# A two-layer vision tower in fp32: projection biases as a contraction row, kept rows on GpSimd, and new queue orders

## The diff under test

Six things are done together.

1. The projection biases of the four attentions become row 96 of the first half of the projection weights (`pbias`, a load of its own), against a row of ones kept under the channels (`with_ones`). GpSimd's residual adds of stages A0, A1, A2 and A3 go, and VectorE adds the projection to `H` instead of `RB`. The broadcast row of biases has three entries instead of seven.
2. The unweighted normalised rows ("nh") of norms "a" and "c" are written by GpSimd instead of VectorE.
3. For scaled transposes (k in `GAINS`) ScalarE writes the whole value alone, and VectorE copies the upper part from it and subtracts; before, ScalarE wrote the upper part and VectorE the whole one, both from PSUM.
4. The gumbel weight moves from the hidden values (upper and lower part) to the sum of the second layer.
5. The position rows are a piece ahead of the patch rows, the patch rows of block 0 are added in two steps, and the lower part of `qkv0` is shared by GpSimd and VectorE.
6. All four lists and `IDLE` are given anew. `IDLE` now counts 70 in 31 places, before 66 in 27. VectorE now begins with ("cp", 0), ("qs", 0), ("c", 0), ("ql",), ("x", 0, 0), ("cs",); the lower part of the patch weights is made in "cs". TensorE makes the values "v" of attention 1 ahead of the scores, and runs ("s", "M", 1) ahead of ("h", "E0", 0, 0).

```diff
...
-BROWS = ["conv_b", "A0_bp", "A1_bp", "mlp_b2", "A2_bv", "A3_bp", "fc2_b"]
+BROWS = ["conv_b", "mlp_b2", "fc2_b"]
...
-IDLE = {
-    ("k", 0, 0): 6, ("T", 0, 1, 0): 3, ("T", 0, 1, 3): 3, ("k", 1, 0): 2, ("O", 0, 1): 2, ("x", 1, 1): 1,
-    ("v", 1, 0, 0): 1, ("v", 1, 0, 1): 1, ("s", "M", 0): 1, ("x", 3, 0): 1, ("gate", 0): 3, ("x", 3, 1): 7,
...
+IDLE = {('x', 0, 0): 1, ('k', 0, 0): 5, ('T', 0, 1, 0): 2, ('W', 0, 1, 1): 1, ('q', 1, 0): 4, ('O', 0, 1): 3, ('W', 1, 1, 2): 1, ('O', 1, 1): 2, ('s', 'M', 0): 2, ('x', 3, 0): 7, ('s', 'M', 1): 1, ('gate', 0): 1, ('gate', 1): 1, ('x', 4, 0): 1, ('s2', 0): 3, ('z2', 0): 2, ('x', 4, 1): 1, ('s2', 1): 4, ('x', 5, 1): 2, ('T', 3, 0, 2): 5, ('T', 3, 1, 1): 1, ('T', 3, 1, 3): 3, ('h', 'F', 0, 0): 2, ('O', 3, 1): 3, ('p', 3, 1): 3, ('h', 'F', 1, 0): 2, ('h', 'F', 1, 2): 1, ('h', 'V1', 1, 0): 2, ('h', 'V1', 1, 1): 2, ('h', 'V2', 1, 1): 1, ('s', 'V1', 1): 1}
...
                 for t in range(BTILES):
                     at = b * BLOCK + t * TILE
                     for k in range(2):
-                        last = mm(g[:, t, :], OT[:, k, at:at + TILE], w[:, k, 0:DIM], start=(k == 0), stop=(k == 1))
+                        n = HALF + 1 - k
+                        last = mm(g[:, t, :], with_ones[0:n, k, at:at + TILE], w[0:n, k, 0:DIM], start=(k == 0), stop=(k == 1))
...
+                if k in GAINS:
+                    gain, shift = GAINS[k][b]
                     for a in range(2):
-                        gain, shift = GAINS[k][b]
-                        A(whole[:, a, :], g[:, a, :], ACT.Identity, bias=gcol(shift, a), scale=gcol(gain, a)).then_inc(act_step, 1)
-                        act_steps[0] += 1
-                    act.wait_ge(act_step, act_steps[0])
+                        A(whole[:, a, :], g[:, a, :], ACT.Identity, bias=gcol(shift, a), scale=gcol(gain, a)).then_inc(xs_whole, 1)
+                    return
...
+            def patch_rows(b):
+
+                g = gslots(("c", b), TILE, BTILES)
+                lo = 0
+                if b == 0:
+                    lo = BTILES - 1
+                    dve.wait_ge(first_patches, 1)
+                    v.tensor_tensor(H[:, 0:lo, :], g[:, 0:lo, :], pos_sb[:, 0:lo, :], ALU.add).then_inc(dve_step, 1)
+                    steps[0] += 1
                 wait_full(dve, ("c", b))
-                out_of(("c", b), v.tensor_tensor(H[:, bt(b), :], gslots(("c", b), TILE, BTILES), pos_sb[:, bt(b), :], ALU.add))
+                at = slice(b * BTILES + lo, (b + 1) * BTILES)
+                out_of(("c", b), v.tensor_tensor(H[:, at, :], g[:, lo:BTILES, :], pos_sb[:, at, :], ALU.add))
...
+                for a, rows in ((0, slice(0, 128)), (1, slice(REST, 128))):
+                    if k in GAINS:
+                        dve.wait_ge(xs_whole, 2 * SCALED_X.index((k, b)) + a + 1)
+                        link(v.tensor_copy(upper[rows, a, :], whole[rows, a, :]))
+                    else:
+                        dve.wait_ge(xs_hi, 2 * PLAIN_X.index((k, b)) + a + 1)
+                    src = whole if k in GAINS else g
+                    v.tensor_tensor(lower if a == 0 else upper[0:REST, 1, :], src[rows, a, :], upper[rows, a, :].bitcast(F32),
+                                    ALU.subtract).then_inc(xs_lo, 1)
...
-                ins = v.tensor_tensor(Y[:, first:first + 2, :], g[:, 0:2, :], RB[:, first:first + 2, :], ALU.add)
+                ins = v.tensor_tensor(Y[:, first:first + 2, :], g[:, 0:2, :], H[:, first:first + 2, :], ALU.add)
...
                 if rnd in WIDTH:
                     wait_emptied(dve, ("h", rnd, b, i))
-                    j = BRANCH[rnd, b]
-                    v.tensor_scalar(hid[HID_AT[rnd, b]][0][:, 2 * i:2 * i + 2, :].rearrange("p u t -> p (u t)"), tmp,
-                                    gum[:, j:j + 1], None, ALU.mult).then_inc(hid_hi, 1)
+                    v.tensor_copy(hid[HID_AT[rnd, b]][0][:, 2 * i:2 * i + 2, :].rearrange("p u t -> p (u t)"), tmp).then_inc(hid_hi, 1)
                 dve.wait_ge(hid_hi, n + 1)
                 hi, lo = [p[:, 2 * i:2 * i + 2, :].rearrange("p u t -> p (u t)") for p in hid[HID_AT[rnd, b]]]
-                if (rnd, b) in BRANCH:
-                    j = BRANCH[rnd, b]
-                    v.scalar_tensor_tensor(out=lo, in0=tmp, scalar=gum[:, j:j + 1], in1=hi.bitcast(F32), op0=ALU.mult,
-                                           op1=ALU.subtract).then_inc(hid_lo, 1)
-                else:
-                    v.tensor_tensor(lo, tmp, hi.bitcast(F32), ALU.subtract).then_inc(hid_lo, 1)
+                v.tensor_tensor(lo, tmp, hi.bitcast(F32), ALU.subtract).then_inc(hid_lo, 1)
...
+                def weighted(dst, ps, rest):
+                    if (rnd, b) not in BRANCH:
+                        return v.tensor_tensor(dst, ps, rest, ALU.add)
+                    j = BRANCH[rnd, b]
+                    return v.scalar_tensor_tensor(out=dst, in0=ps, scalar=gum[0:TILE, j:j + 1], in1=rest, op0=ALU.mult,
+                                                  op1=ALU.add)
...
+            def keep_rows(norm, b):
+                pool.wait_ge(rstd, RSTD_NO[norm, b] + 2)
+                for t in range(b * BTILES, (b + 1) * BTILES):
+                    ins = g.tensor_scalar(H[:, t, :], Y[:, t, :], mv[:, t, 0:1], rs[:, 0, t:t + 1], ALU.subtract, ALU.mult)
+                ins.then_inc(kept, 1)
...
```

More of the change, by code:

```diff
@@ L178 @@
 SPLIT_X = [p[1:] for p in ORDER if p[0] == "x" and p[1] != X_OF[2]]
-BOTH_X = [x for x in SPLIT_X if x[0] in (1, 3, 5, 6)]
+SCALED_X = [x for x in SPLIT_X if x[0] in (1, 3, 5, 6)]
+PLAIN_X = [x for x in SPLIT_X if x[0] in (0, 2)]
 SPLIT_A = [0, 1, 3]
 CAST_NO = {("ws", r, i): 2 * r + i for r in range(len(ROUNDS)) for i in range(2)}
-IDLE = {
[5 rows of a table removed]
-}
+IDLE = {('x', 0, 0): 1, ('k', 0, 0): 5, ('T', 0, 1, 0): 2, ('W', 0, 1, 1): 1, ('q', 1, 0): 4, ('O', 0, 1): 3, ('W', 1, 1, 2): 1, ('O', 1, 1): 2, ('s', 'M', 0): 2, ('x', 3, 0): 7, ('s', 'M', 1): 1, ('gate', 0): 1, ('gate', 1): 1, ('x', 4, 0): 1, ('s2', 0): 3, ('z2', 0): 2, ('x', 4, 1): 1, ('s2', 1): 4, ('x', 5, 1): 2, ('T', 3, 0, 2): 5, ('T', 3, 1, 1): 1, ('T', 3, 1, 3): 3, ('h', 'F', 0, 0): 2, ('O', 3, 1): 3, ('p', 3, 1): 3, ('h', 'F', 1, 0): 2, ('h', 'F', 1, 2): 1, ('h', 'V1', 1, 0): 2, ('h', 'V1', 1, 1): 2, ('h', 'V2', 1, 1): 1, ('s', 'V1', 1): 1}
@@ L228 @@
 HIDDEN_NO, SECOND_NO, VALUES_NO = _numbered("h"), _numbered("s"), _numbered("v")
+READS_FIRST = {}
+for _p in ORDER:
+    if _p[0] in ("k", "q", "vt"):
+        READS_FIRST.setdefault(_p[1:], _p[0])
 NORMS = {"a": 2, "ln2": 1, "b": 1, "c": 2, "n2": 1, "d": 1}
@@ L233 @@
 _at = 0
-for _p in [p for p in VECTOR_ORDER if p[0] in ("n", "nh")]:
+for _p in [p for p in VECTOR_ORDER if p[0] == "n"]:
     _at += BTILES
@@ L252 @@
 RSTD_NO = {n: 2 * i for i, n in enumerate([_norm(p) for p in POOL_ORDER if _norm(p)])}
+KEPT_NO = {p[1:]: i for i, p in enumerate([p for p in POOL_ORDER if p[0] == "nh"])}
 PROJ_NO = {p: i for i, p in enumerate([p for p in ORDER if p[0] == "p"])}
@@ L284, in tower @@
         qkv_sb = {a: qkv_at[a % 2] for a in range(4)}
-        proj_sb = {a: sb(f"proj{a}_sb", [HALF, 2, DIM]) for a in range(4)}
-        proj3s_sb = sb("proj3s_sb", [HALF, 2, DIM])
+        proj_all = sb("proj_sb", [HALF + 1, 4, 2, DIM])
+        proj_sb = {a: proj_all[:, a, :, :] for a in range(4)}
+        proj3s_sb = sb("proj3s_sb", [HALF + 1, 2, DIM])
         raw = [sb("raw_w1", [128, 2, HIDDEN]), sb("raw_w2", [128, HK, DIM])]
@@ L321, in tower @@
         QT = sb("QT", [HALF, 2, TOKENS])
-        KT = sb("KT", [HALF, 2, TOKENS])
+        with_ones = sb("KT", [HALF + 1, 2, TOKENS])
+        KT = with_ones[0:HALF]
         OT = KT
@@ L399, in tower @@
         ones_set = sem("ones_set")
+        first_patches = sem("first_patches")
         conv_hi, conv_lo = sem("conv_hi"), sem("conv_lo")
         warm_set = sem("warm_set")
+        bias_row = sem("row_of_ones_set")
         kb_dve = sem("keys_spread_dve")
@@ L416, in tower @@
         normed = sem("normed")
+        kept = sem("normed_rows_kept")
         resid = sem("residual_ready")
@@ L500, in _ @@
             load("brows", brows_sb[:], brows.partition_broadcast(128))
-            load("proj0", proj_sb[0][:], proj0)
+            load("pbias", proj_all[HALF:HALF + 1, :, 0, :], pbias)
+            load("proj0", proj_sb[0][0:HALF, :, :], proj0)
             load("qkv1", qkv_sb[1][:], inw)
-            load("proj1", proj_sb[1][:], outw)
+            load("proj1", proj_sb[1][0:HALF, :, :], outw)
             load_raw(0, mw1)
@@ L508, in _ @@
             load("eb2", eb2_sb[:], eb2)
-            load("proj3", proj_sb[3][:], proj3)
+            load("proj3", proj_sb[3][0:HALF, :, :], proj3)
             load_raw(2, ew1[:, 0, :, :])
@@ L513, in _ @@
             load("qkv2", qkv_sb[2][:, :, 0:2 * DIM], qkv2)
-            load("proj2", proj_sb[2][:], proj2)
+            load("proj2", proj_sb[2][0:HALF, :, :], proj2)
             load_raw(4, ew1[:, 1, :, :])
@@ L587, in patches @@
```

(130 more changed lines are left out.)

53 lines of the change are left out of this document (19 added, 34 removed), and 94 rows, old and new, of tables (IDLE, ORDER, POOL_ORDER, SCALAR_ORDER).

## The computation

```python
def _ln(x, g, b):                      # _layernorm: the same without g and b
    m = mean(x); v = mean((x - m) ** 2)
    return (x - m) * rsqrt(v + 1e-5) * g + b

def _L0_attn_ref(x, w_qkv, b_qkv, w_proj, b_proj):   # 12 heads of 16, 36 tokens, 16 images
    q, k, v = split(x @ w_qkv + b_qkv)
    A = (q * HEAD_DIM ** -0.5) @ k.T
    numerator = 1.0 + A + 0.5 * A * A
    return (numerator / numerator.sum(-1)) @ v @ w_proj + b_proj

def _L0_ffn_ref(x, ...):
    ctx = softmax_attention(_ln(x, ln1_g, ln1_b) @ in_w.T + in_b)
    x = x + ctx @ out_w.T + out_b
    x = x + gelu(x @ mlp_w1 + mlp_b1) @ mlp_w2 + mlp_b2
    xm = _ln(x, ln2_g, ln2_b)
    comb = top-2 softmax gates of xm over 4 experts
    return x + sum(comb[e] * (gelu(xm @ exp_w1[e] + exp_b1[e]) @ exp_w2[e] + exp_b2[e]) for e in range(4))

h = patches(x) @ conv_w + conv_b + pos                   # [576 tokens, 192]
h = _layernorm(h + _L0_attn_ref(h, ...))                 # norm "a"
h = _layernorm(h + _L0_ffn_ref(h, ...))                  # norm "b"; attention 1, rounds M, E0..E3
h = _layernorm(h + _L1_attn_ref(h, Wq, bq, Wk, bk, Wv, bv))   # norm "c"; attention 2, one head
h = _layernorm(h + _L1_ffn_ref(h, gumbel_weights, ...))  # norm "d"; attention 3, rounds F, V1, V2
# in the last one the second half of the images sums three branches, branch i weighted by
# gumbel_weights[i], with 192, 96 and 64 channels kept
```

## The kernel as it stood

| | |
|---|---|
| time, median of three | 305.27 us (304.51 to 305.72) |
| profiled execution, time / span | 304.99 us / 303.1 us |
| TensorE matmul busy | 284.0 us (94%) |
| VectorE busy | 209.9 us (69%), 474 instructions |
| ScalarE busy | 167.8 us (55%), 332 instructions |
| GpSimd busy | 65.5 us (22%), 69 instructions |
| mean granted TensorE clock | 0.987 |
| the chain that ended last | TensorE 75%, VectorE 13%, issue 5%, ScalarE 5%, GpSimd 1% |

### One profiled run, no edit

One profiled execution on the slowest core, in us unless ns is written; L12 is line 12 of the kernel. 1 busy time (PEld: TensorE's weight loads), 2 busy tenths in 40 slices (PEclk: granted clock), 3 DMA queues, 4 the chain that ended last, 5 costly groups with the idle time before them and its releaser, 6 DMA issues.

```text
span 303.1 us, 6662 instructions
## 1 busy us (share of the span) xinstructions
PE 284.0 (94%) x2668; PEld 255.6 (84%) x2668; DVE 209.9 (69%) x474; ACT 167.8 (55%) x332; POOL 65.5 (22%) x69
## 2 busy tenths in 40 slices
PE   8799999989999999999999999989998999999991
PEld 5797987868788889999999999788887878898991
DVE  2594568788867495893624836748897998476985
ACT  1367874347877367374857550841476548716420
POOL 0365802150230210400000000304116045010401
PEclk9999999988999999999999999999999999999997
DMA  6990003000301103114030402202000000000001
GB/s 208 363 333 1 2 3 107 0 0 2 117 34 45 63 1 94 66 16 168 2 104 12 137 37 80 58 4 58 2 0 2 0 2 1 2 2 0 2 26 32
DMA packets 6926, 16.59 MB, mean 55 GB/s; under 512 B 1165, under 2 KB 3889, under 8 KB 6897
## 3 DMA queue, kind: packets, MB, share of 16 engines
q1 hardware_dynamic: 5840, 15.05, 15.3%
q10 hardware_dynamic: 1056, 1.13, 1.4%
HBM read 15.29 MB, written 0.88 MB: 53 GB/s over the span
## 4 chain that ended last, share of the span: by engine, by line
PE 75%; DVE 13%; issue 5%; ACT 5%; POOL 1%; POOLq 0%; DVEq 0%; ACTq 0%
PE R L555 7%; PE R L556 6%; PE R L557 6%; PE G L562 5%; PE G L566 4%; PE G L564 4%; PE G L563 4%; PE G L565 4%; PE R L714 4%; PE R L680 4%; PE G L650 4%; PE G L630 3%; PE G L662 2%; PE G L544 2%; PE R L695 2%
## 5 line engine op out<-in xcount | busy, mean ns | idle before, releaser
L1015 ACT ACTIVATE hid_tmp<-G,hcols_sb 128x288 f32<-128x288 f32 x84 | 37.1, 494 | 33.6 <-PE G L566 25.1
L555 PE MATMUL R<-w_parts,hid_hi 128*96 128x192 f32 x216 | 54.7, 253 | 0.1
L556 PE MATMUL R<-w_parts,hid_hi 128*96 128x192 f32 x216 | 54.4, 252 | 0.0
L557 PE MATMUL R<-w_parts,hid_lo 128*96 128x192 f32 x216 | 54.3, 252 | 0.0
L1525 POOL TENSOR_TENSOR rs<-shifted_var,mhalf 96x2 f32<-96x2 f32 (+2 forms) x24 | 17.6, 733 | 149.0 <-DVE shifted_var L1143 148.9
L1296 DVE TENSOR_TENSOR hid_lo<-hid_tmp,hid_hi 128x576 fp32r<-128x576 f32 x33 | 25.1, 771 | 16.8 <-ACT hid_hi L1027 16.8
L555 PEld LDWEIGHTS R<-w_parts,hid_hi 128*96 128x96 f32 x216 | 34.8, 161 | 0.7 <-issue 0.7
L557 PEld LDWEIGHTS R<-w_parts,hid_lo 128*96 128x96 f32 x216 | 34.9, 162 | 0.0
L556 PEld LDWEIGHTS R<-w_parts,hid_hi 128*96 128x96 f32 x216 | 34.9, 162 | 0.0
L1027 ACT ACTIVATE hid_hi<-hid_tmp 128x576 fp32r<-128x576 f32 x33 | 22.6, 685 | 3.1 <-PE R L557 2.1
L1302 DVE TENSOR_TENSOR w_parts<-raw_w,w_parts 128x768 fp32r<-128x768 f32 (+1 forms) x24 | 19.8, 851 | 5.9 <-ACT w_parts L1044 5.8
(11 more groups left out here) (181 smaller groups left out, 716.7 us busy)
## 6 DMA issues: line engine op xcount, KB each, us to landing
raw_w<-in_ew SPq DMA_DIRECT2D x4, 768.0 KB, 4.3
raw_w<-in_ew SPq DMA_DIRECT2D x4, 576.0 KB, 4.6
keys<-in_x SPq DMA_DIRECT2D x3, 288.0 KB, 5.2
keys<-in_x SPq DMA_DIRECT2D x1, 864.0 KB, 10.5
raw_w<-in_mw SPq DMA_DIRECT2D x1, 768.0 KB, 14.8
raw_w<-in_fw SPq DMA_DIRECT2D x1, 768.0 KB, 4.7
brows_sb<-in_brows SPq DMA_DIRECT2D x1, 675.5 KB, 12.3
values<-in_conv_w ACTq DMA_DIRECT2D x2, 288.0 KB, 4.6
```

Of the source, the lines that this page charges most:

```text
L555: mm(o, w[0], m[0], start=start, stop=False)
L556: mm(o, w[0], m[1], start=False, stop=False)
L557: return mm(o, w[1], m[0], start=False, stop=stop)
L1015: out_of(turn, A(tmp[:, u, :], gbanks(turn, 128, BLOCK)[:, u, :], ACT.Gelu, bias=hcols_sb[:, bias, 2 * i + u:2 * i + u + 1]))
```

## Measured

The kernel now needs 1.5% less time.

The changed kernel took 300.81 us (median of four, 299.19 to 301.37), the kernel before 305.30 us beside it (304.51 to 305.72). The ratio is 0.9847, with a 95% interval of 0.9801 to 0.9893.

What follows compares the result with a forecast made beforehand. The prediction took TensorE to bound the kernel and summed 305.3 - 0.5 (start) - 1.5 (VectorE work) - 1.5 (lists) + 0.5 (fillers) + 0.2 (last sums) = 302.5 us, with a range from 299.5 to 306.0 us.

Steps and rivals of the forecast that it cites:

- TensorE bounds the kernel, and only its waits and fillers can move: Whole kernel: matmuls fill 284.0 of 303.1 us; only 19.1 us of idle TensorE and 17.6 us of fillers can be won.
- The idle time that was counted: TensorE's 19.1 us idle: 1.5 us before the first matmul, about 7.7 us in the last window, some 10 us short waits.
- 0.5 us at the start, with the patch sum 1.2 us earlier: Start: patch sum ends about 1.2 us earlier, but ScalarE stands for a load until 13.71 us, so only 0.5 us gained.
- 10 us or more off VectorE, worth 1.5 us: Scaled sums, kept rows and hidden pieces: VectorE loses 10 us or more, mostly off the path; 1.5 us gained.
- stays about as long: Scaled transposes: their own chain keeps about its length, a copy taking the place of a second pass from PSUM.
- 1.5 us of short waits by the new lists: TensorE's short waits: the new lists may close another 1.5 us of them.
- 0.5 us for more fillers, 0.2 us for the weighted last sums: Four more fillers cost at most 1.3 us, counted as 0.5 us; the weighted last sums add some 0.2 us.
- The way to the other side, near 308 us: Attention 3 and each norm: lists wait worse than before, ending near 308 us; chance of slower by over 0.5%: 0.16.

## Review

### Why the prediction was right in its time, and where its steps failed

**The main cause.** Neither part of the change gives the gain; it comes from the two together. With the kernel's new work but its old lists the best variant took 305.15 us (ratio 0.9993), with the old work and the new lists 305.94 us (1.0037), and with both 300.81 us (0.9847, that is 4.5 us less than the 305.30 us before). The new lists give TensorE values and scores to make while a norm is computed, where the path of the kernel before ran for 7 us through VectorE and GpSimd; that pays only if VectorE and GpSimd are done in time. In the traces of the two kernels the first feed-forward product began at 88.0 instead of 92.1 us, and TensorE's idle time between the first projection and the last matmul fell from 8.7 to 5.3 us.

Each part of the work that was put back alone into the changed kernel cost time. GpSimd's eight residual sums took it to 302.56 us, 2.4 us by the ratios; the scaled transposes made as before to 301.70 us and the kept rows on VectorE to 300.72 us, 0.7 us each by the ratios and not clear of noise. The start varies between executions, with the first projection anywhere from 15.24 to 16.73 us in these kernels. Counted from the first projection on, the one profiled execution of each takes 2.8, 2.0 and 1.5 us longer than the changed kernel's, 6.2 us together, where the old work in the new lists takes 5.7 us longer. By these traces the three parts are the work that the new lists need gone.

Of the sums' cost, 2.4 us lay in one place of attention 3, where two VectorE instructions of 0.17 and 0.46 us took 1.56 and 1.55 us, each beside a GpSimd instruction of two tensor inputs. As plain copies in the same places the same steps gave 301.03 us, and cost 1.1 us in the trace. Such holds, added up over all VectorE instructions beside GpSimd (each one's time over the shortest of its form), are 9.2 us in the kernel before, 7.2 us in the changed one, 9.4 us with the old work in the new lists and 12.4 us with the new work in the old lists. The last number may be why the new work won nothing there; no run shows that.

The Trainium skill, page "SBUF — State Buffer", section "Who interferes with whom", says that a VectorE instruction with two SBUF inputs, or one in a two-port mode, contends with a GpSimd instruction that reads SBUF, and that the later one waits for the whole of the other. The trace agrees for GpSimd's long two-input instructions: 0.17 us became 1.49 us in the kernel before, ending with the keys.

**TensorE bounds the kernel, and only its waits and fillers can move.** Right that TensorE bounds it, and too narrow in what can be won. From the first projection to the last matmul 3.4 us came out of idle time, and 2.9 us out of busy time (272.1 to 269.2 us), though the fillers' own busy time grew from 21.0 to 22.3 us. At most 1.7 us of the 2.9 us are the stretch of 3.4 us at half clock that the profiled execution of the kernel before had and the changed one's did not; the rest was not isolated. That stretch is not the cause of the gain: the new work in the old lists had none ahead of its last matmul and took 305.15 us. Of 14 other executions of the kernel before, on one chip, the four with a mean granted clock of 0.987, as in the profiled one, took 305.7 to 306.6 us, and the ten with a higher one still 304.0 to 305.2 us.

**The idle time that was counted.** Nearly right: the last window reaches 0.9 us past the span, so 6.8 and not 7.7 us of it are idle (6.7 us behind the last matmul), and the short waits were nearer 11 than 10 us.

**0.5 us at the start, with the patch sum 1.2 us earlier.** Wrong, both were zero. The patch sum ended at 13.20 us, before at 13.11 us, and the first projection began at 15.62 us, before at 15.58 us. The sum waited for the patch products, which ended at 12.81 instead of 11.34 us, the first nine of them at half the pace in this execution. With the residual sums put back the start has the same pieces and only two matmuls went at that pace: there the products ended at 11.83 us, the transposes at 13.11 us, ScalarE stood for its load until 13.58 us, and the first projection began at 15.24 us. So the change of the start can be worth some 0.3 us, and the load, which I had seen, takes the rest.

**10 us or more off VectorE, worth 1.5 us.** The size of the work was off: 6.9 us were taken off (209.9 to 203.0 us). The 16 scaled sums (9.2 us) left 16 copies (4.9 us), the twelve kept rows took 4.4 us with them, but the six hidden pieces only fell from 700 to 660 ns, and VectorE was given half of the lower part of `qkv0` (1.2 us). The step from work to time failed too: it took busy time as the price, with a fixed gain wherever TensorE waits. In the old lists this work was worth nothing (0.9993), in the new ones 5.8 us (1.0037 to 0.9847). That the scaled transposes' own chain "stays about as long" was wrong as well: made as before, they cost 2.0 us in the trace.

**1.5 us of short waits by the new lists.** Wrong as a term of its own: alone the lists cost 0.4%. Work and lists were forecast at 3.0 us as two separate gains, and brought some 4.5 us as one, net of fillers and last sums. The sum of 302.5 us came out 1.7 us too high because its misses partly cancel: 1.5 us too little for these two and 0.7 us charged for fillers and last sums, against 0.5 us credited at the start. That the total came so close is in part luck.

**0.5 us for more fillers, 0.2 us for the weighted last sums.** The fillers grew from 132 to 140 records, as the table of fillers said; no run isolates their cost in time. The last sums cost twice the term: behind the last matmul the changed kernel takes 7.09 us, before 6.70 us, and every run with the new work agrees with the one and every run with the old work with the other. From the transposes of block 1 in the last feed-forward to the last sum the changed kernel also took 0.4 us longer (22.86 against 22.46 us), with more fillers there.

**The way to the other side, near 308 us: GpSimd's kept rows in front of its keys in attention 3, and VectorE's serial copy and subtraction at each norm.** The first was real in its kind, though not in this kernel. The changed kernel does run the three kept rows (219.54 us) ahead of the keys (222.49 us), and the inverse deviations behind them still began 0.30 us after their input: the last mixing of attention 2 stands earlier on TensorE, and so do the rows on GpSimd. With the old lists the rows (2.98 us, from 227.8 us) stood ahead of the inverse deviations of the next block, TensorE waited 1.39 us and ran 6.8 us at half clock, and the kernel took 307.45 us. With the rows behind, 305.15 us. The second did not come: the serial copy and subtraction are 0.7 us (ratios) to 2.0 us (traces) faster than the two passes from PSUM.

### What to carry to other kernels

A hand-made order of pieces and the cost of each piece are one design: new work in the old order lost 0.8% (with one piece moved it came out even), old work in the new order lost 0.4%, and together they won 1.5%. So test a redesign only after the order is made anew, and do not add up the parts. Where the start of a kernel varies, compare traces from the first piece behind it: here this brought out parts of 1.5 and 2.0 us that the medians hid. Work that "only" sits on an idle helper engine can still stop the engine beside it: look for instructions of one form whose duration is many times their group's shortest, and for the helper's instruction that ends with them. In the one case tried, moving GpSimd's keys from one link of the same path to the next won nothing (306.06 us): the hold was as long there.

### What the runs showed of the hardware

- A VectorE instruction with one or two SBUF inputs that starts while GpSimd runs a long two-input instruction (keys or a sum, 1.4 us and more) can stand until that ends: 1.49 us instead of 0.17 us, 1.55 instead of 0.46 us, 1.68 instead of 0.37 us. The profile counts this as busy time of VectorE, and its chain shows it as "issue".
- Not all are held. The statistics of a norm, with one SBUF input, ran on beside a residual sum, as in these lines of GpSimd and VectorE in the kernel before (two of them, of 0.35 us each), and a normalised row that began at 231.79 us took its usual 0.37 us beside inverse deviations of 0.77 us that had begun at 231.66 us.

```profile
59.76 1.41 POOL L1483 TENSOR_TENSOR RB<-H,brows_sb 96x576 f32<-96x576 f32 x1 [10.13 <-DVE H L1165]
```

```profile
60.18 0.61 DVE L1130 BATCH_NORM_STATS2 bst<-Y 96x6 f32<-96x192 f32 x2
```

- VectorE's reductions and subtractions that read PSUM run on: beside GpSimd's keys (82.73 to 84.36 us in the kernel before) they took 0.60 and 0.61 us, as alone. Here is VectorE beside six kept rows of GpSimd's (231.07 to 237.13 us, new work in the old lists with the kept rows behind), instructions with one tensor input and two scalars:

```profile
231.11 0.57 DVE L1166 TENSOR_SCALAR NRM<-Y,mv,rs 96x192 f32<-96x192 f32 x1 [0.30 <-POOL rs L1520]
...
232.77 0.46 DVE L1212 CAST XT_hi<-XT 128x288 fp32r<-128x288 f32 x1 [0.57 <-ACT XT L933]
233.27 0.64 DVE L1216 TENSOR_TENSOR XT_lo<-XT,XT_hi 128x288 fp32r<-128x288 f32 x1
...
234.87 0.59 DVE L1242 TENSOR_REDUCE mx<-R 100x12 f32<-100x432 f32 x1
```

- These rows stretch VectorE's instructions by 0.2 us at most (0.57 for 0.37 us, 0.64 for 0.46 us), though each row takes about 1.0 us. This is less than the full wait that the Trainium skill states in "SBUF — State Buffer", section "Who interferes with whom"; the measurement decides.
- One kept row takes GpSimd 1,014 ns and VectorE 370 ns, 2.7 times. The Trainium skill, "GPSIMD Engine Reference", section "Engine selection", calls GpSimd roughly at line rate for one input. That holds for its copy of three such tiles (0.66 us, where VectorE's copies of 288 elements take 0.31 us, an estimated 0.6 us for 576) and not for this instruction with two scalars per partition.
- Short waits of TensorE can be followed by a stretch at half of its clock, 1.2 of 2.4 GHz: 3.4 us in the kernel before behind a 2.6 us window with 2.14 us busy, 6.8 us in the slowest experiment, beginning 1.0 us after a wait of 1.39 us. In its profiled execution the changed kernel had none between its first projection and its last matmul.
